# GNN kernel: first adjacency pass with a ring of five buffers, one column-sum accumulator and a shared first norm

### What is the reference?

```python
h = jnp.maximum(_layernorm(x, axis=-1), 0.0)
# first layer, two rounds of it:
A = M / (jnp.sum(M, axis=0, keepdims=True) + EPS)
mask = A > THRESH
W = jnp.where(mask, A, 0.0)
T = h @ W_in + b_in
weighted_sum = jnp.einsum('ji,jd->id', W, T)
weight_sum = jnp.sum(W, axis=0)
agg = jnp.where(has_edge[:, None], weighted_sum / (weight_sum[:, None] + EPS), T)
...
```

### What does the change do?

- The first pass uses five buffers: the three of before, the buffer zb, and the half of s1 that starts at column 2048. The second pass keeps three; its loads wait for the buffers' last use in the first.
- The column sums of both parts go into one accumulator in the first half of PSUM, which the first matmul starts; the memset of PSUM is gone, and the thresholds are made in one operation instead of two.
- Of the first norm's 16 blocks VectorE scales eight (in two groups, each with its ReLU) and ScalarE the other eight, ahead of its first tile. VectorE subtracts tile 0 ahead of the split of the norm (make_pair), and the other 15 tiles behind it.
- The loops of the first pass are written out; TensorE tells the end of the column sums once instead of after each tile.

```diff
         raw = [arena[:, s * N:(s + 1) * N] for s in range(3)]
+        ring = raw + [flat(zb), s1[:, N:2 * N]]
         tail = arena[:, 2 * N:3 * N]
         rawT0 = arena[:, N:2 * N]
...
         lnshift = sb("lnshift", [P, NB])
 
         NORMS = ("ln0", "ln1_0", "ln1_1", "ln2", "ln3", "ln4", "ln5", "ln6", "ln7", "ln8")
-        SPLIT = ("ln2", "ln3", "ln4", "ln5", "ln6", "ln7", "ln8")
-        done_before = {"ln2": 0, "ln3": 12, "ln4": 16, "ln5": 24, "ln6": 24 + FRONT, "ln7": 24 + 2 * FRONT,
-                       "ln8": 24 + 2 * FRONT + GRP}
+        SPLIT = ("ln0", "ln2", "ln3", "ln4", "ln5", "ln6", "ln7", "ln8")
+        done_before = {"ln0": 0, "ln2": 8, "ln3": 20, "ln4": 24, "ln5": 32, "ln6": 32 + FRONT, "ln7": 32 + 2 * FRONT,
+                       "ln8": 32 + 2 * FRONT + GRP}
 
         made = {}
...
+
+        def ring_uses(s):
+
+            return NB // len(ring) + (s < NB % len(ring))
 
...
             def rows(ap):
                 return ap.rearrange("(b p) d -> p b d", p=P)
 
-            def stream(src, turn):
+            def first_pass(src):
+
+                for n in range(NB):
+                    s = n % len(ring)
+                    if n >= len(ring):
+                        sp.wait_ge(sg(f"raw_free{s}"), n // len(ring))
+                    load(ring[s], src[n * P:(n + 1) * P, :], f"raw_in{s}")
+
+            def second_pass(src):
 
                 for s in range(3):
-                    if turn:
-                        sp.wait_ge(sg(f"raw_free{s}"), slot_uses(s))
+                    sp.wait_ge(sg(f"raw_free{s}"), ring_uses(s))
                     load(raw[s], src[s * P:(s + 1) * P, :], f"raw_in{s}")
                 with sp.Fori(1, NB // 3) as i:
                     for s in range(3):
-                        sp.wait_ge(sg(f"raw_free{s}"), i + slot_uses(s) * turn)
+                        sp.wait_ge(sg(f"raw_free{s}"), i + ring_uses(s))
                         load(raw[s], src[bass.ds(i * (3 * P) + s * P, P), :], f"raw_in{s}")
-                sp.wait_ge(sg("raw_free0"), NB // 3 + slot_uses(0) * turn)
+                sp.wait_ge(sg("raw_free0"), NB // 3 + ring_uses(0))
                 load(raw[0], src[(NB - 1) * P:NB * P, :], "raw_in0")
 
             def store_weights(name):
...
-            stream(t["adj"], 0)
-            stream(t["adj"], 1)
+            first_pass(t["adj"])
+            second_pass(t["adj"])
...
 
             squares = [n for tiles, _, _ in ahead.values() for n in tiles[1::2]]
 
-            def split_high():
-
-                def tile(n, s, i):
-                    act.wait_ge(sg(f"raw_in{s}"), i * 16 + 16)
-                    nc.scalar.activation(big[:, 0, n, :], raw[s], ACT.Copy, scale=M_SCALE,
-                                         accum_out=rowsum[:, bass.ds(n, 1)]).then_inc(sg("high_adj"), 1)
-
-                each_tile(act, tile)
-
-            root("ln0")
-            split_high()
+            scaled(xb, pa, range(8, NB), "ln0", ACT.Relu, range(NB))
+            for n in range(NB):
+                s = n % len(ring)
+                act.wait_ge(sg(f"raw_in{s}"), 16 * (n // len(ring) + 1))
+                nc.scalar.activation(big[:, 0, n, :], ring[s], ACT.Copy, scale=M_SCALE,
+                                     accum_out=rowsum[:, n:n + 1]).then_inc(sg("high_adj"), 1)
             copy(arena[:, 0:N], ps[:, 0:N], "raw1")
             act.wait_ge(sg("wprod"), 1)
             nc.scalar.activation(wa1, ps[:, N:N + H], ACT.Copy).then_inc(sg("wprod_out"), 1)
...
 
             pe.wait_ge(sg("consts"), 4)
 
-            def colsum_tile(n, s, i):
-                pe.wait_ge(sg(f"raw_free{s}"), i + 1)
+            for n in range(NB):
+                pe.wait_ge(sg(f"raw_free{n % len(ring)}"), n // len(ring) + 1)
                 for c in range(NCH):
                     for a in range(2):
-                        mm = nc.tensor.matmul(ps[:, (c + 4 * a) * CH:(c + 4 * a + 1) * CH], ones16[:, :],
-                                              big[:, a, n, c * CH:(c + 1) * CH], start=False, stop=False,
-                                              skip_group_check=True)
-                mm.then_inc(sg("colsum_mm"), 1)
-
-            each_tile(pe, colsum_tile)
+                        mm = nc.tensor.matmul(ps[:, c * CH:(c + 1) * CH], ones16[:, :],
+                                              big[:, a, n, c * CH:(c + 1) * CH], start=n == 0 and a == 0,
+                                              stop=n == NB - 1 and a == 1)
+            mm.then_inc(sg("colsum_mm"), 1)
 
             pe.wait_ge(sg("thresholds"), 1)
             pe.wait_ge(sg("h0_pair"), 1)
...
                 v.scalar_tensor_tensor(out=lnshift[:, some], in0=mean, scalar=-0.5, in1=lninv[:, some], op0=ALU.mult,
                                        op1=ALU.mult).then_inc(sg("ln_scale"), 1)
 
+            def scaled_here(src, dst, c, relu=True):
+
+                for b in range(4 * c, 4 * c + 4):
+                    v.tensor_scalar(dst[:, b, :], src[:, b, :], lninv[:, b:b + 1], lnshift[:, b:b + 1],
+                                    ALU.mult, ALU.add)
+                dve.drain()
+                if relu:
+                    some = slice(4 * c, 4 * c + 4)
+                    return v.tensor_scalar(dst[:, some, :], dst[:, some, :], 0.0, None, ALU.max)
+
             def make_pair(src, name):
 
                 step(v.tensor_scalar(pair[:, 0, :, :], src, V_SCALE, None, ALU.mult))
...
-            def split_low():
-
-                def tile(n, s, i):
-                    dve.wait_ge(sg("high_adj"), n + 1)
-                    v.scalar_tensor_tensor(out=big[:, 1, n, :], in0=raw[s], scalar=M_SCALE, in1=big[:, 0, n, :],
-                                           op0=ALU.mult, op1=ALU.subtract).then_inc(sg(f"raw_free{s}"), 1)
-
-                each_tile(dve, tile)
-
+            def split_low(n):
+
+                s = n % len(ring)
+                dve.wait_ge(sg("high_adj"), n + 1)
+                v.scalar_tensor_tensor(out=big[:, 1, n, :], in0=ring[s], scalar=M_SCALE, in1=big[:, 0, n, :],
+                                       op0=ALU.mult, op1=ALU.subtract).then_inc(sg(f"raw_free{s}"), 1)
 
             marker = [sb(f"marker{s}", [P, 1]) for s in range(2)]
 
 
-            step(v.memset(ps[:, :], 0.0))
-
             dve.wait_ge(sg("x_in"), 16)
-            layernorm(xb[:, :, :], pa[:, :, :], D, "ln0")
+            for b in range(NB):
+                v.bn_stats(lnstats[:, b, :], xb[:, b, :])
+            dve.drain()
+            scale(slice(0, NB), "ln0")
+            dve.drain()
+            for c in range(2):
+                scaled_here(xb, pa, c)
+            dve.drain()
+            split_low(0)
+            dve.wait_ge(sg("ln_done"), 8)
             make_pair(pa[:, :, :], "h0_pair")
-            split_low()
+            for n in range(1, NB):
+                split_low(n)
             dve.wait_ge(sg("w0_in"), 16 * 7)
 
             thr = flat(zb)
-            dve.wait_ge(sg("colsum_mm"), NB)
-            step(v.tensor_scalar(thr, ps[:, 0:N], THRESH / M_SCALE, THRESH * EPS, ALU.mult, ALU.add))
-            tell(v.scalar_tensor_tensor(out=thr, in0=ps[:, N:2 * N], scalar=THRESH / M_SCALE, in1=thr,
-                                        op0=ALU.mult, op1=ALU.add), "thresholds")
+            dve.wait_ge(sg("colsum_mm"), 1)
+            tell(v.tensor_scalar(thr, ps[:, 0:N], THRESH / M_SCALE, THRESH * EPS, ALU.mult, ALU.add), "thresholds")
 
             def mask_tile(n, s, i):
-                dve.wait_ge(sg(f"raw_in{s}"), i * 16 + 16 * (slot_uses(s) + 1))
+                dve.wait_ge(sg(f"raw_in{s}"), i * 16 + 16 * (ring_uses(s) + 1))
                 v.tensor_tensor(mask16, raw[s], thr, ALU.is_gt).then_inc(sg(f"raw_free{s}"), 1)
-                dve.wait_ge(sg(f"raw_free{s}"), i + (slot_uses(s) + 1))
+                dve.wait_ge(sg(f"raw_free{s}"), i + (ring_uses(s) + 1))
                 for a in range(2):
                     m = big[:, a, n, :]
                     v.tensor_tensor(m, m, mask16, ALU.mult).then_inc(sg("mask_mul"), 1)
```

More of the change, by code:

```diff
@@ L1267, in _ @@
             dve.drain()
[L1269 to L1277, removed]
             for c in range(NCH):
```

### What did one profiled run look like?

One profiled execution on the slowest core, in us unless ns is written; L12 is line 12 of the kernel. 1 busy time (PEld: TensorE's weight loads), 2 busy tenths in 40 slices (PEclk: granted clock), 3 DMA queues, 4 the chain that ended last, 5 costly groups with the idle time before them and its releaser, 6 DMA issues.

```text
span 1335.9 us, 12176 instructions
## 1 busy us (share of the span) xinstructions
PE 880.0 (66%) x3816; PEld 544.1 (41%) x3816; DVE 971.6 (73%) x2098; ACT 636.1 (48%) x720; POOL 40.0 (3%) x57
## 2 busy tenths in 40 slices
PE   2669867947997699963215655578521655666798
PEld 0223356424343344441003535467200443555754
DVE  7789997155767667647979799892897979988520
ACT  3600011024766564625376777623638676852510
POOL 0000000001800000000000000000000000000000
PEclk9989988876999799986557867789755786768899
DMA  6865200056012130220000000000000000111511
GB/s 237 321 220 205 101 4 16 16 237 267 1 63 94 47 126 32 95 95 0 0 0 1 1 0 1 1 1 5 0 0 0 1 0 1 64 64 64 221 63 31
DMA packets 18830, 90.06 MB, mean 67 GB/s; under 512 B 2544, under 2 KB 7888, under 8 KB 8400
## 3 DMA queue, kind: packets, MB, share of 16 engines
q1 hardware_dynamic: 18768, 89.34, 17.7%
HBM read 71.51 MB, written 17.83 MB: 67 GB/s over the span
## 4 chain that ended last, share of the span: by engine, by line
DVE 38%; PE 29%; ACT 18%; issue 6%; DMA 4%; DVEq 4%; SPq 1%; ACTq 0%
ACT matrix_parts L556 5%; ACT matrix_parts L558 5%; PE ps L874 4%; PE ps L938 4%; DVE matrix_parts L1453 4%; PE ps L1055 4%; DVE matrix_parts L1359 3%; PE ps L681 3%; PE ps L928 3%; DVE s L1198 3%; DVE matrix_parts L1621 2%; ACT matrix_parts L538 2%; DMA arena<-in_adj 2%; DVE matrix_parts L1548 2%; DVE matrix_parts L1202 2%
## 5 line engine op out<-in xcount | busy, mean ns | idle before, releaser
L909 PE MATMUL ps<-s 64*128 64x512 f32 x256 | 99.3, 920 | 169.0 <-ACT matrix_parts L529 133.5
L909 PEld LDWEIGHTS ps<-s 64*128 64x128 f32 x256 | 33.4, 280 | 221.1 <-ACT matrix_parts L529 151.8
L556 ACT ACTIVATE matrix_parts<-matrix_parts 128x2048 f16<-128x2048 f32 x50 | 99.8, 1997 | 29.3 <-DVE matrix_parts L1412 18.5
L410 ACT ACTIVATE arena<-ps 128x512 f32<-128x512 f32 (+3 forms) x24 | 22.4, 954 | 190.4 <-PE ps L724 93.3
L1359 DVE TENSOR_REDUCE matrix_parts<-ps 128x1 f32<-128x2048 f32 x32 | 73.0, 2286 | 52.0 <-PE ps L909 51.8
L928 PE MATMUL ps<-ident,matrix_parts 128*128 128x128 f32 x416 | 69.0, 337 | 59.7 <-DVE matrix_parts L1621 23.9
L529 ACT ACTIVATE matrix_parts<-ps,matrix_parts 128x2048 f32<-128x2048 f32 x26 | 51.1, 1965 | 118.4 <-DVE matrix_parts L1359 118.1
L681 PE MATMUL ps<-matrix_parts,s 128*128 (+1 forms) x372 | 88.3, 396 | 20.3 <-DVE matrix_parts L1202 15.4
L558 ACT ACTIVATE matrix_parts<-matrix_parts 128x2048 f16<-128x2048 f32 x50 | 99.4, 1988 | 0.0
L938 PE MATMUL ps<-pb,matrix_parts 128*128 128x128 f32 x512 | 78.9, 327 | 24.1 <-ACT matrix_parts L538 24.1
L928 PEld LDWEIGHTS ps<-ident,matrix_parts 128*128 128x128 f32 x416 | 62.1, 177 | 75.1 <-issue 53.3
(11 more groups left out here) (316 smaller groups left out, 1728.9 us busy)
## 6 DMA issues: line engine op xcount, KB each, us to landing
arena<-in_adj SPq DMA_DIRECT2D x32, 1024.0 KB, 4.8
matrix_parts<-in_adjT SPq DMA_DIRECT2D x16, 1024.0 KB, 7.2
matrix_parts<-layer_weights SPq DMA_DIRECT2D x16, 1024.0 KB, 4.9
layer_weights<-arena SPq DMA_DIRECT2D x11, 1024.0 KB, 3.8
layer_weights<-zb SPq DMA_DIRECT2D x5, 1024.0 KB, 3.8
arena<-in_W SPq DMA_DIRECT2D x1, 1024.0 KB, 4.8
out<-zb SPq DMA_DIRECT2D x4, 256.0 KB, 2.8
pb<-in_W_inT SPq DMA_DIRECT2D x2, 128.0 KB, 5.0
```

The costliest lines, as they stand in the source:

```text
L556: nc.scalar.activation(unread_relu, e, ACT.Relu, scale=-1.0, bias=t, accum_out=act_relu[:, u:u + 1]).then_inc(sg("act_sums"), 1)
L909: mm = nc.tensor.matmul(ps[:, o:o + CH], qT[rows, (g * GRP + u) * P:(g * GRP + u + 1) * P], kT[rows, c * CH:(c + 1) * CH], start=True, sto ...
```

### How fast was the old version?

| | before |
|---|---|
| time, median of 3 runs | 1340.79 us (1338.09 to 1342.97) |
| the profiled execution's own time | 1338.39 us |
| its span | 1335.9 us |
| busy share of the span: TensorE | 66% |
| VectorE | 73% |
| ScalarE | 48% |
| TensorE's granted clock, mean | 0.822 of full speed |

### What was expected?

It took the three-buffer ring as the bound, then VectorE: 21.78 plus 36.8 us ends the pass near 58.6, 59.6 with waits; masking near 64.5, 13.9 us earlier, so 1340.8 - 13.9 = 1326.9; predicted 1327 us, 1321 to 1333.

### Faster or slower?

Faster: a run takes 1.2% less time than it did.

| | before | after |
|---|---|---|
| time, median of 4 runs of each | 1339.45 us | 1321.86 us (1318.02 to 1326.69) |
| ratio, 95% interval | | 0.9875 (0.9837 to 0.9913) |
| span of the profiled execution | 1335.9 us | 1321.3 us |
| first pass ends (last subtraction) | 71.47 us | 58.85 us |
| masking starts | 78.36 us | 63.87 us |

The interval stands for 11.7 to 21.8 us. The profiled spans differ by 14.6 us, and 14.49 of that is there when masking starts.

The account below looks back on a forecast made before the run.

Parts of the forecast that it names:

- The wait in the ring, and what goes with it: First pass: a three-buffer turn takes 3.0 us a tile, five buffers allow 1.8; pass ends near 59.6 instead of 71.5.
- VectorE as the new bound: First pass with five buffers: VectorE becomes the bound at 2.3 us a tile, with the DMA just beside it.
- VectorE's term: First pass: VectorE works without a gap from about 21.78, 16 x 2.3 = 36.8 us, ending near 58.6.
- the allowance for the loads: First pass: 1 us added for leftover waits, as loads and subtraction run at nearly one pace, giving 59.6.
- The shared norm cancels: Before the first subtraction: VectorE loses eight small operations but waits for ScalarE's eight blocks and a tile; about nothing.
- The memset is worth nothing: Start of the kernel: the memset lay in front of a 2.24 us wait for x, so removing it gains nothing.
- The second pass's first load ends last, not the thresholds: Between pass and masking: thresholds there after 4.6 us, but the load takes 4.72, so masking starts near 64.5.
- What follows moves along: After masking starts: the rest is unchanged and moves 13.9 us earlier, 1340.8 - 13.9 = 1326.9.
- The way to slower: First pass: loads land no faster and ScalarE's norm blocks delay its first tile 5 us, about 1344; slower 0.02.

### Why the direction and the size were right, and where the steps were not

The main cause: with three buffers a tile's load could only be issued when an older tile had been subtracted, so load, ScalarE and VectorE followed each other in each turn of the ring, 9.1 us for three tiles. Two more buffers take this wait away. The five buffers alone, put into the kernel before with the loops that serve them written out, made masking start at 66.54 instead of 78.36 us, 11.8 of the 14.5 us, and gave a ratio of 0.9860 (0.9816 to 0.9903). The whole change with three buffers, its loops written out as well, kept only 3.7 us and gave 0.9957 (0.9937 to 0.9978); a late load costs that kernel some 1.3 us more than the changed one, by estimate.

- *The wait in the ring, and what goes with it.* The prediction put the pass's end at 59.6 us and the start of masking at 64.5; the trace has 58.85 and 63.87. The forecast time of 1327 us lies 5 us above the median of 1321.86. Of the measured 17.6 us (interval 11.7 to 21.8) the trace shows 14.5 at this stage, against 13.9 in the forecast; no stage explains the rest, which is of the size of the swings told below.
- *VectorE as the new bound.* This step failed, though its number came out near. It made VectorE the bound at 2.3 us a tile, while its own reading of the loads, 2.46 us, was the slower pace. It reckoned 16 subtractions of 2.3 us from 21.78, that is 58.6, and 1 us for waits. Without a gap a subtraction costs 2.2 us (five in 11.1 us on the chain of waits), and with the loads made half as long from tile 8 on VectorE alone ended the pass at 56.0 us. With full loads the last six tiles come at the pace of the loads, 2.48 us, one of them 1 us late, and the pass ends at 58.85. So VectorE's term was 2.6 us too long (1.2 by the start of tile 1, 22.9 instead of 24.1 us, and 1.4 by the pace) and the allowance for the loads 1.85 us too short. That the two errors nearly cancelled, and the pass's end came out within 0.8 us, is luck. Tile loads of 1,048,576 bytes every 2.48 us are 423 GB/s. The Trainium skill ("Perfetto Trace Analysis", section "Roofline") gives about 435 GB/s as what a core's 16 DMA engines carry together; the trace stays just under it.
- *The shared norm cancels.* This put its worth at nothing, and it has some: with five buffers and the norm and its split on VectorE ahead of the first subtraction, that subtraction started 4.0 us later (21.24 instead of 17.22), ScalarE started tiles 10 to 13 (counted from 0) 0.9 us later, and the pass ended 1.4 us later. The last 0.5 us came with a late tile.
- *The memset is worth nothing.* Borne out: the first subtraction started at 21.32 us with the memset and at 21.24 without it, in two kernels with five buffers and the norm on VectorE alone.
- *The second pass's first load ends last, not the thresholds.* The gap between pass and masking was forecast at 4.9 us and is 5.0, against 6.9 before. But the chain of waits ends it with the thresholds: the load was issued at 58.9 us and took 4.7, so it landed at about 63.6, and the threshold operation ended at 63.64. It is a tie. What the step missed is a longer wait before the thresholds: 2.07 us in the kernel before, 2.49 in the changed one, so the operation that went, 2.3 us, gave 1.9. As far as the profile tells, the column sums are not the reason, as the last eight matmuls took 1.90 us in both. VectorE's wait for them ended at 60.87 us, and the threshold operation began 0.47 us after that ("issue": time in which the engine waited for nothing that the profile shows):

```profile
60.85 0.02 DVEq L1211
60.88 0.47 issue
61.35 2.30 DVE zb L1212
```

In the kernel before that step took 0.05 us. One accumulator in place of two doesn't make the difference by itself, as the changed kernel with the norm on VectorE alone has one accumulator too:

```profile
63.25 0.02 DVEq L1202
63.27 0.05 issue
63.32 2.30 DVE zb L1203
```

- *What follows moves along.* It does on balance in the two profiled executions, with swings. Right behind the masks the same 16 transposes of TensorE took 1.97 us in the kernel before and 3.61 in the changed one:

```profile
164.35 1.97 PE L667 MATMUL ps<-ident,arena 128*128 128x128 f32 x16 [1.97 <-ACT arena L410]
```
```profile
149.86 3.61 PE L674 MATMUL ps<-ident,arena 128*128 128x128 f32 x16 [1.97 <-ACT arena L422]
```

The windows of 30 us around them (us; busy time of TensorE, its weight loads, VectorE, ScalarE and GpSimd; granted clock, DMA share, GB/s) show a granted clock of 0.89 and 0.83 of full speed, a mean of its two levels of 2.4 and 1.2 GHz. Over the transposes alone it was 1.00 in the kernel before and 0.54 in the changed one; TensorE had idled 1.97 us ahead of them in both, and no run shows why it fell in one only.

```profile
160.50:190.50 30.00, 22.45 (x114) 18.55 (x113) 27.75 (x20) 6.48 (x6) 0.00 (x0) 0.89 0.10 25
```
```profile
146.00:176.00 30.00, 21.52 (x103) 17.42 (x102) 25.51 (x19) 6.57 (x6) 0.00 (x0) 0.83 0.09 26
```

Going by the same VectorE instructions, the lead shrank from 14.5 to 12.2 us by 188 us of the kernel before, and was 14.6 again at the end. With the five buffers alone 11.8 us at the start of masking became 15.4 at the end, and with the norm on VectorE alone 12.5 became 17.7. These swings of 2.3 to 5.2 us are of the size of what the smaller parts of the change bring, 2.7 us, so one execution of each can't show those in the whole time.

- *The way to slower.* It supposed that ScalarE's norm blocks delay its first tile by 5 us, a figure for which no row stood. The tile started at 15.20 instead of 12.44 us, 2.8 later, and VectorE's first subtraction still came 4.6 us earlier (17.22 instead of 21.78).

### What carries over to other kernels?

Where each turn of a ring has a load in series with two engines, add up one turn, divide it by the buffers, and compare it with each engine's and the loads' own pace: that says which wait the next buffer buys and what binds afterwards. Price an engine's pace from tiles that it worked off without a gap, and the loads' pace from loads that were queued together. When two paces lie within some 12% of each other (2.2 and 2.48 us), the slower one binds once the tiles that lay ready are used up, here from the eleventh of 16 tiles on, so the sum needs both.

### What was not expected of the hardware?

In each of the five kernels whose first pass is written out, one tile of its last third came late; in the changed kernel it started 3.51 us after the one before it (48.57 to 52.08) instead of 2.48. The DMA view of that stretch, 48.8 to 50.6 us (queue, kind: packets, MB, share of 16 engines), has a load of instructions among the matrix's packets:

```profile
q1 hardware_dynamic: 105, 0.74, 99.4%
q8 instruction: 1, 0.02, 3.8%
```

3.8% of 16 engines in 1.8 us is 1.09 us of one engine, and the tile was 1.03 us late. One matrix packet right behind it took 0.79 us, where most of them take 0.31. It fits that a tile is there only when the last engine has brought its share, so that a delay of 1.09 and 0.48 us on one of 16 full engines holds up the whole tile by some part of it. The same packet of 1.09 us went with a tile 0.8 us late in the kernel with the five buffers alone, and 1.6 us late in the changed kernel with the norm on VectorE alone; why the lateness differs no run shows. The Trainium skill ("Advanced Engine Details and Errata", section "ISA Cache") gives 16 KB, or 256 instructions, as the size of a line of the instruction cache; the packet's 16,384 bytes in the trace agree. All five kernels with written-out loops have one such packet in their first pass, and the kernel before has none in its first 90 us. That the written-out loops cause it is argued from this and not tried.

The 0.47 us between the end of VectorE's wait and its threshold operation isn't explained. It is there in the three kernels whose first norm is shared (0.47, 0.47 and 0.48 us), and it is 0.05 us in the three with the norm on VectorE alone, with two accumulators or one. The wait of 3.04 us in the changed kernel with the norm on VectorE alone has another reason: TensorE idled 2.14 us before the late tile's sums, its granted clock was 0.50 from 60.2 to 61.4 us, its lower level, and its last 16 matmuls took 5.31 us, where eight took 1.90 in the kernel before and in the changed one.
